# Gated attention and mixture of experts on eight cores: the last score chunk in two 16-bit halves, query weights in two transfers, another order of the down projection

**Trace summary.** The page is one execution under the profiler, slowest core; times in us unless marked ns, Lnnn a source line. Parts: engine busy times, 40 slices in busy tenths (PEclk is TensorE's granted clock), DMA queues, the critical chain, the costliest instruction groups (busy, mean ns, idle before and its releaser), DMA issues.

```text
span 48.0 us, 1172 instructions; the slowest of 8 cores (47.5 to 48.0 us)
## 1 busy us (share of the span) xinstructions
PE 42.3 (88%) x421; PEld 31.1 (65%) x421; DVE 32.7 (68%) x87; ACT 33.5 (70%) x76; POOL 22.7 (47%) x39
## 2 busy tenths in 40 slices
PE   2999988999979999957999999999999999983900
PEld 0333227889449776917787878999999668942800
DVE  2125494499699999899797979797321287889420
ACT  0664078699999999996999999979594254990000
POOL 4770000130157979799699999970800024027000
PEclk9999999999999999999999999999999999999996
DMA  0498740399979820000000000000000000000001
GB/s 0 94 228 80 208 188 0 58 317 312 250 183 313 316 82 14 0 0 0 0 0 0 0 20 0 7 0 14 0 0 0 0 0 0 0 0 0 0 0 55
DMA packets 1525, 3.29 MB, mean 68 GB/s; under 512 B 176, under 2 KB 880, under 8 KB 1520
## 3 DMA queue, kind: packets, MB, share of 16 engines
q1 hardware_dynamic: 1232, 3.05, 22.7%
q10 hardware_dynamic: 288, 0.17, 2.2%
HBM read 3.16 MB, written 0.07 MB: 67 GB/s over the span
## 4 chain that ended last, share of the span: by engine, by line
PE 42%; ACT 24%; DVE 13%; DMA 9%; issue 4%; POOL 3%; SPq 1%; DVEq 0%; POOLq 0%; ACTq 0%
PE ps L263 17%; DMA cs<-in_ctx 9%; PE ps L325 6%; ACT p L534 5%; PE ps L317 4%; ACT ph L536 4%; ACT qa L517 4%; PE ps L362 3%; PE ps L364 3%; PE ps L360 3%; ACT L570 3%; ACT qb L522 2%; PE ps L376 2%; PE ps L357 2%; ACT zc L558 2%
## 5 line engine op out<-in xcount | busy, mean ns | idle before, releaser
L242 POOL TENSOR_TENSOR pl<-p,ph 128x512 f16<-128x512 f32 x14 | 16.0, 1157 | 3.4 <-ACT ph L536 2.9
L694 DVE TENSOR_REDUCE mx<-ps 128x2 f16<-128x1024 f32 x8 | 9.8, 1225 | 0.7 <-PE ps L263 0.5
L534 ACT ACTIVATE p<-ps 128x512 f32<-128x512 f32 x16 | 9.6, 602 | 0.1
L536 ACT ACTIVATE ph<-ps 128x512 f16<-128x512 f32 x15 | 9.1, 606 | 0.0
L325 PE MATMUL ps<-qb,kb 65*128 65x256 f16 x32 | 6.1, 271 | 1.1 <-DVE qb L698 0.8
L235 POOL COPY qb<-qa 64x768 f16<-64x768 f16 (+1 forms) x3 | 2.2, 749 | 9.7 <-ACT qa L517 9.7
L263 PE MATMUL ps<-warm 128*16 128x512 f16 x14 | 5.9, 606 | 0.9 <-POOL warm L214 0.9
L362 PE MATMUL ps<-vm,ph 128*128 128x64 f16 x60 | 6.3, 195 | 0.0
L360 PE MATMUL ps<-vm,ph 128*128 128x65 f16 x60 | 6.3, 193 | 0.0
L364 PE MATMUL ps<-vm,pl 128*128 128x65 f16 x60 | 6.3, 192 | 0.0
L317 PE MATMUL ps<-qa,ka 128*128 128x256 f16 x32 | 6.1, 272 | 0.0
(11 more groups left out here) (127 smaller groups left out, 84.4 us busy)
## 6 DMA issues: line engine op xcount, KB each, us to landing
wof<-in_wof SPq DMA_DIRECT2D x1, 768.0 KB, 8.0
wgus<-in_wgus SPq DMA_DIRECT2D x1, 580.0 KB, 9.0
wq<-in_wq SPq DMA_DIRECT2D x1, 512.0 KB, 5.9
wf<-in_wf SPq DMA_DIRECT2D x1, 512.0 KB, 4.8
cs<-in_ctx SPq DMA_DIRECT2D x2, 128.0 KB, 3.4
wd<-in_wd SPq DMA_DIRECT2D x1, 256.0 KB, 8.4
pars<-in_par ACTq DMA_DIRECT2D x1, 103.0 KB, 4.5
xs<-in_x ACTq DMA_DIRECT2D x1, 64.0 KB, 2.8
```

Of the source, the lines that this page charges most:

```text
L242: nc.gpsimd.tensor_tensor(pl[:, n % PSLOTS, :], p32[:, n % PSLOTS, :], ph[:, n % PSLOTS, :], ALU.subtract).then_inc(pl_ready, 1)
L534: last = nc.scalar.activation(p32[:, n % PSLOTS, :], bank_of(n), ACT.Exp, scale=SM_SCALE)
L536: last = nc.scalar.activation(ph[:, n % PSLOTS, :], bank_of(n), ACT.Exp, scale=SM_SCALE)
L694: nc.vector.tensor_reduce(mx[:, hs], bM, AX_X, ALU.max).then_inc(mx_ready, 1)
```

**Timings so far.**

| what | value |
|---|---|
| median of 3 runs | 50.41 us (50.08 to 50.44) |
| the profiled execution | 50.15 us, span of its slowest core 48.0 us |
| busy, share of the span | TensorE 88%, ScalarE 70%, VectorE 68%, GpSimd 47% |
| shares of the chain that ended last | TensorE 42%, ScalarE 24%, VectorE 13%, DMA 9% |
| mean granted TensorE clock, cores 0 to 7 | 0.982 to 1.000 |
| last warm-up matmul ends | 6.75 us |
| second context half on the chain | 4.28 us from 1.15 us |
| feed-forward matmuls, first half, begin | 14.47 us |
| exponentials of chunk 15 (`p32` alone) | 33.34 us, 0.60 us long |

**Computes.**

```
x1  = x + tanh(g0) * attn(layernorm(x), ctx)
out = x1 + tanh(g1) * moe(layernorm(x1))

attn(x, ctx):                     # x: 4 x 256 x 128, ctx: 4 x 512 x 128
    xn, cn = ln(x), ln(ctx)
    q = xn @ Wq                   # 16 heads of 64, scaled by 1/8
    k, v = cn @ Wkv               # one key and one value head of 64 for all
    o = softmax(q @ k.T) @ v      # per head
    return o @ Wo + (silu(gate) * h) @ Wff2      # h, gate = xn @ Wff1

moe(x):
    scores = sigmoid(x @ gate_w.T)                 # 8 experts in 4 groups
    keep 2 groups by their summed biased scores, then the best 4 experts
    w = chosen scores, normalised, times 2.5
    routed = sum_e w_e * (silu(x @ Wg_e) * (x @ Wu_e)) @ Wd_e
    return routed + (silu(x @ Wg_s) * (x @ Wu_s)) @ Wd_s
```

**Modification.** Chunk 15 now has a 16-bit high from ScalarE like the others, its low is subtracted on VectorE, and `v32` and its preparation are gone. The products of the last unit are made in four passes, highs and lows of its two chunks, with three units of the output projection between them. The query weights load in two transfers, columns for the first batch of heads and then, behind the second context half, the rest; the feed-forward weights wait for the second. In the down projection the first half of the routed experts comes ahead of the shared expert.

```
--- before.py
+++ after.py
@@ -36,8 +36,7 @@
     CHUNKS = 2 * UNITS
     CT = JT // 2
 
-    SPLIT = CHUNKS - 1
-    DVE_LOWS = (CHUNKS - 3,)
+    DVE_LOWS = (CHUNKS - 3, CHUNKS - 1)
...
@@ -195,9 +194,13 @@
             for half in range(2):
                 ts = slice(half * CT, (half + 1) * CT)
                 sp.dma_start(cs[:, ts, :], c_t[:, ts, :]).then_inc(ld_c[half], 16)
-            sp.dma_start(wq[:, :], wq_d).then_inc(ld_q, 16)
-
-            sp.wait_ge(ld_q, 16)
+            q0 = 2 * P
+            sp.dma_start(wq[:, 0:q0], wq_d[:, 0:q0]).then_inc(ld_q[0], 16)
+
+            sp.wait_ge(ld_c[1], 16)
+            sp.dma_start(wq[:, q0:], wq_d[:, q0:]).then_inc(ld_q[1], 16)
+
+            sp.wait_ge(ld_q[1], 16)
             sp.dma_start(wf1[:, :], wf1_d).then_inc(ld_f, 16)
             sp.dma_start(wof2[:, :, :], wof2_d.rearrange("p (k d) -> p k d", d=DIM)).then_inc(ld_o, 16)
             sp.dma_start(wgus[:, :], wgus_d).then_inc(ld_g, 16)
...
-            for n in range(SPLIT):
+            for n in range(CHUNKS):
                 if n not in DVE_LOWS:
                     pool.wait_ge(p_done, n + 1)
...
@@ -270,8 +273,10 @@
             def project_queries(i):
                 a, b = QBATCH[i]
                 if i == 0:
-                    pe.wait_ge(ld_q, 16)
+                    pe.wait_ge(ld_q[0], 16)
                     pe.wait_ge(xnT_ready, 1)
+                elif i == 1:
+                    pe.wait_ge(ld_q[1], 16)
                 elif i == 2:
                     pe.wait_ge(kb_ready, 1)
                 for u in range(a, b):
@@ -328,42 +333,55 @@
 
             def outputs(u):
 
-                o = b_o[u]
                 if u == UNITS - 2:
                     pe.wait_ge(mx_ready, UNITS)
                 elif u >= 1:
-                    pe.wait_ge(on_ready, min(u, UNITS - 2))
+                    pe.wait_ge(on_ready, u)
                 else:
                     pe.wait_ge(vl_ready, 1)
                     pe.wait_ge(ff_ready, 1)
-
-                tiles = list(range(JT)) if u < UNITS - 1 else list(range(CT, JT)) + list(range(CT))
-                for t in tiles:
-                    n = 2 * u + t // CT
-                    if t % CT == 0:
-                        if n >= SPLIT:
-                            pe.wait_ge(v32_ready, 2)
-                            pe.wait_ge(p_done, n + 1)
-                        elif n in DVE_LOWS:
-                            pe.wait_ge(pl_dve, DVE_LOWS.index(n) + 1)
-                        else:
-                            pe.wait_ge(pl_ready, n + 1 - sum(m < n for m in DVE_LOWS))
+                for j in range(2):
+                    output_lows_wait(2 * u + j)
+                    for t in range(j * CT, (j + 1) * CT):
+                        for h in range(2):
+                            output_highs(u, t, h, first=(t == 0 and h == 0))
+                            last = output_lows(u, t, h, end=(t == JT - 1))
+                last.then_inc(o_done, 1)
+
+            def output_lows_wait(n):
+                if n in DVE_LOWS:
+                    pe.wait_ge(pl_dve, DVE_LOWS.index(n) + 1)
+                else:
+                    pe.wait_ge(pl_ready, n + 1 - sum(m < n for m in DVE_LOWS))
+
+            def output_highs(u, t, h, first):
+                n, c0 = 2 * u + t // CT, (t % CT) * 2 * P + h * P
+                nc.tensor.matmul(b_o[u][:, h * OW:(h + 1) * OW], ph[:, n % PSLOTS, c0:c0 + P], vm[:, t, 0:OW],
+                                 start=first, stop=False, skip_group_check=True)
+                nc.tensor.matmul(b_o[u][:, h * OW:h * OW + DH], ph[:, n % PSLOTS, c0:c0 + P], vm[:, t, OW:VW],
+                                 start=False, stop=False, skip_group_check=True)
+
+            def output_lows(u, t, h, end):
+                n, c0 = 2 * u + t // CT, (t % CT) * 2 * P + h * P
+                return nc.tensor.matmul(b_o[u][:, h * OW:(h + 1) * OW], pl[:, n % PSLOTS, c0:c0 + P], vm[:, t, 0:OW],
+                                        start=False, stop=end, skip_group_check=True)
+
+            def last_highs(j):
+                u = UNITS - 1
+                if j == 0:
+                    pe.wait_ge(on_ready, UNITS - 2)
+                pe.wait_ge(p_done, 2 * u + j + 1)
+                for t in range(j * CT, (j + 1) * CT):
                     for h in range(2):
-                        c0 = (t % CT) * 2 * P + h * P
-                        ones = slice(h * OW, (h + 1) * OW)
-
-                        first, end = (t == tiles[0] and h == 0), (t == tiles[-1])
-                        if n >= SPLIT:
-                            nc.tensor.matmul(o[:, ones], p32[:, n % PSLOTS, c0:c0 + P], v32[:, t % CT, :],
-                                             start=first, stop=False, skip_group_check=True)
-                            continue
-                        nc.tensor.matmul(o[:, ones], ph[:, n % PSLOTS, c0:c0 + P], vm[:, t, 0:OW],
-                                         start=first, stop=False, skip_group_check=True)
-                        nc.tensor.matmul(o[:, h * OW:h * OW + DH], ph[:, n % PSLOTS, c0:c0 + P], vm[:, t, OW:VW],
-                                         start=False, stop=False, skip_group_check=True)
-                        last = nc.tensor.matmul(o[:, ones], pl[:, n % PSLOTS, c0:c0 + P], vm[:, t, 0:OW],
-                                                start=False, stop=end, skip_group_check=True)
-                last.then_inc(o_done, 1)
+                        output_highs(u, t, h, first=(t == 0 and h == 0))
+
+            def last_lows(j):
+                u = UNITS - 1
+                output_lows_wait(2 * u + j)
+                for t in range(j * CT, (j + 1) * CT):
+                    for h in range(2):
+                        last = output_lows(u, t, h, end=(t == JT - 1))
+                return last
 
             def transpose_output(u):
                 pe.wait_ge(on_ready, u + 1)
@@ -447,9 +465,14 @@
             u = UNITS - 1
             block_feed_forward(range(FF_EARLY, FT))
             transpose_output(u - 2)
-            outputs(u)
+            last_highs(0)
+            block_output(range(0, 2))
+            last_highs(1)
+            last_lows(0)
+            block_output([2])
+            last_lows(1).then_inc(o_done, 1)
             transpose_output(u - 1)
-            block_output(range(0, u - 2))
+            block_output(range(3, u - 2))
             pe.wait_ge(ld_g, 16)
             pe.wait_ge(centre_set, 1)
             mm(b_wr[:, 0:I + E], centre[:, :], wgus[:, C_UP + EI:C_UP + EI + I + E]).then_inc(wr_done, 1)
@@ -495,13 +518,13 @@
             pe.wait_ge(sel_ready, 1)
             mm(b_sel[:, 0:P], sel[:, 0:P], ident[:, :]).then_inc(sel_done, 1)
             pe.wait_ge(ld_d, 32)
-            for p in range(EP):
-                if p == 0:
+            for half in range(2):
+                pe.wait_ge(hc_ready, half + 1)
+                for p in range(half * PAIRS, (half + 1) * PAIRS):
+                    last = mm(b_d[:, 0:DIM], hcT[:, p, :], wd[:, p, :], start=(p == 0), stop=(p == EP - 1))
+                if half == 0:
                     pe.wait_ge(hs_ready, 1)
                     mm(b_so[:, 0:DIM], hsT[:, :], wds[:, :]).then_inc(so_done, 1)
-                if p % 2 == 0:
-                    pe.wait_ge(hc_ready, p // 2 + 1)
-                last = mm(b_d[:, 0:DIM], hcT[:, p, :], wd[:, p, :], start=(p == 0), stop=(p == EP - 1))
             last.then_inc(d_done, 1)
 
         @block.scalar
@@ -531,10 +554,8 @@
                 act.wait_ge(s_done, n + 1)
                 if n >= PSLOTS:
                     act.wait_ge(o_done, (n - PSLOTS) // 2 + 1)
-                last = nc.scalar.activation(p32[:, n % PSLOTS, :], bank_of(n), ACT.Exp, scale=SM_SCALE)
-                if n < SPLIT:
-                    last = nc.scalar.activation(ph[:, n % PSLOTS, :], bank_of(n), ACT.Exp, scale=SM_SCALE)
-                last.then_inc(p_done, 1)
+                nc.scalar.activation(p32[:, n % PSLOTS, :], bank_of(n), ACT.Exp, scale=SM_SCALE)
+                nc.scalar.activation(ph[:, n % PSLOTS, :], bank_of(n), ACT.Exp, scale=SM_SCALE).then_inc(p_done, 1)
 
             def gates_tanh(half):
 
@@ -714,6 +735,12 @@
                 nc.vector.scalar_tensor_tensor(ffT[:, 2 * half:2 * half + 2, :], h, 0.5, ag[:, half, :, :], ALU.mult,
                                                ALU.mult).then_inc(ff_ready, 1)
 
+            def lows(n):
+                dve.wait_ge(p_done, n + 1)
+                dve.wait_ge(o_done, (n - PSLOTS) // 2 + 1)
+                nc.vector.tensor_tensor(pl[:, n % PSLOTS, :], p32[:, n % PSLOTS, :], ph[:, n % PSLOTS, :],
+                                        ALU.subtract).then_inc(pl_dve, 1)
+
             query_lows(0)
             dve.wait_ge(ka_ready, 1)
             nc.vector.tensor_tensor(kb[0:DH, :], b_k[0:DH, :], ka[0:DH, :], ALU.subtract).then_inc(kb_ready, 1)
@@ -729,20 +756,13 @@
                     row_of_maxima(u + 1)
                 if u + 2 < UNITS:
```

(19 more changed lines are left out.)

**Predicted.** From about 22 us on, the chain of waits was taken to lie mostly on TensorE. Gains of 0.45 + 0.3 + 0.2 = 0.95 us gave 49.45 us, predicted as 49.5, 8 times in 10 between 49.0 and 50.0 us.

**Outcome.** The kernel now needs 0.83% less time.

The kernel after took 49.87 us in the median of 9 runs (49.70 to 50.06); beside it the kernel before took 50.35 us (50.08 to 50.64). The ratio is 0.9917, with a 95% interval of 0.9894 to 0.9940: 0.42 us faster, where 0.95 us had been forecast. The profiled execution took 49.82 us.

What follows compares the result with a forecast made beforehand.

Steps and rivals of the forecast that it cites:

- the new exponentials and lows are ready in time: End of attention: new eviction and VectorE's lows (0.68 us) ready near 35.3 us, before TensorE asks near 35.6.
- The load of ScalarE's table: End of attention: ScalarE's table load slips 0.6 us, to about 36.3 us, still ahead of its reader.
- 0.45 us forecast: End of attention: gain counted after replacing 0.84 us of 32-bit passes by about 0.37 us of 16-bit matmuls.
- change no sum: End of attention: six output projection passes move ahead of the transpose at 35.66 us, into waiting, without altering any sum.
- The 0.107 us per pass: End of attention: price of each 32-bit pass, from eight in 0.84 us and twelve later ones in 1.29 us.
- the four routed passes run early: Down projection: half the eight passes run at once, the last ends near 45.3 us instead of 45.60, saving 0.3 us.
- 0.2 us, capped by the warm-up matmuls: Start: gain counted; warm-ups hold TensorE until 6.75 us, which caps the gain near 0.4 us.
- The forecast mechanism: Start: with 128 KB of query weights behind it instead of 512 KB, the second context half may land 0 to 0.8 us earlier.
- The danger named: Feed-forward: weights requested late end at 16.2 us, TensorE stands 1.8 us; slower by over 1% was given 0.05.
- The 50.9 us stated for it: Whole kernel: time if the feed-forward weights come late and ScalarE gives back more than was won.
- the three terms: End of attention 0.45 us, down projection 0.3 us and start 0.2 us, all counted as gains.

**Why the sum was half right: the order of the down projection lost time, and passes between matmuls of another kind cost more.**

**The main cause of the gain: the last chunk in 16 bits.** The change makes the last chunk's products in 16 bits instead of 32 and moves six passes of the output projection in between. With this part alone the kernel took 49.93 us beside 50.32 us before, ratio 0.9915 against 0.9917 for the whole change. The prediction had the mechanism: TensorE is what the end of attention waits for, so 32-bit passes turned into 16-bit matmuls are time saved, and the new exponentials and lows are ready in time (the lows end at 35.03 us on the slowest core, and TensorE uses them from 35.56 us on). The load of ScalarE's table did not slip by the 0.6 us that was forecast: the new exponentials filled time in which ScalarE had been idle. The size was off: 0.45 us forecast, 0.28 us measured, from the transpose just ahead of the last unit to `x1`, the step that adds attention to the input (3.93 us before, 3.65 after, alike on every core). The term that failed is the one said to "change no sum", the six moved passes. These six and six others that stay behind them took 1.29 us in one row before, and 0.53 + 0.30 + 0.62 = 1.45 us in three rows after: 0.16 us more, for two more entries from 16-bit matmuls into 32-bit passes. With the six moved passes in one block the stretch fell to 3.57 us: one entry less, 0.08 us less. The transpose of the last unit took 0.15 us instead of 0.11; why is open. The 0.107 us per pass was misread, too, though no sum hangs on it: the row of twelve holds ten passes 0.11 us apart and two of only 72 columns. The price of an entry could be read before the change: two passes behind 16-bit matmuls took 0.30 us there.

**The main cause of the miss: the down projection.** The prediction held that the four routed passes run early, while TensorE otherwise waits, and save 0.3 us. They did start early, 0.56 us behind the start of their products' multiplication instead of 1.06, and the end still came 0.09 us later: from `x1` to the output step 7.68 us instead of 7.59, on all cores. The step that failed priced the ten passes alike and gave the reordering no cost. A change between products on 128 rows and the shared expert's product on 64 rows costs 0.19 us. Before, the shared expert stood first, behind idle time, and only the way out of it was on the path. Now it stands between two groups on 128 rows, and both ways are: it began 0.61 us behind the first pass, and the second group 0.42 us behind it. With its 64 missing rows filled with zeros, and two small memsets near the start as the only other work, these were 0.52 and 0.23 us, the stretch from `x1` to the output step fell to 7.34 us, 0.34 us less, and the kernel took 49.66 us beside 50.24 us. With the old order back, on 64 rows, the stretch was 7.59 us again.

From 7.59 to 7.34 are 0.25 us, nearly the forecast 0.3 us, but most of them are not the order's: the zeros also take away the one crossing of the old order. Without it the old order would take about 7.40 us (an estimate, 7.59 less 0.19), and the new order would be worth some 0.06 us. The old order with the rows filled was not run. The Trainium skill, TensorEngine Tiling (Array Packing), Key Properties, says that changing the tiling mode drains TensorE, and the page lists 64 rows by 128 columns as a mode of its own; the trace fits this, with 0.19 us at each crossing, but no run shows the drain itself.

**The start: sized about right, with another limit behind it.** The prediction counted 0.2 us, capped by the warm-up matmuls. With the query weights in one transfer again the kernel took 50.05 us, ratio 0.9960 against 0.9917. The split is worth 0.35 us in the mean of the cores and 0.16 us on the slowest, which is what counts. The forecast mechanism is there: the second half of the context landed at 3.78 to 4.80 us on the eight cores, and before at 3.65 to 5.43 us. Part of it was missed: the split also takes away a wait for the query weights themselves, which TensorE kept for 0.7 to 1.4 us on three cores of the kernel before. What is left on five of the eight cores is the end of the warm-ups, and that differs from core to core. The danger named, feed-forward weights that come too late, was priced too high: the second part of the query weights landed in 3.5 us on the slowest core, not 5.9, and only on one core did TensorE wait for the feed-forward weights, 0.58 us instead of 1.8. (The 50.9 us stated for it do not follow from that wait either: 49.45 and 1.8 make 51.25.)

**Together.** 0.28 us for the attention part, 0.16 us for the start and 0.09 us lost at the end make 0.35 us; 0.42 us was measured, with an interval of 0.30 to 0.53 us. In the time of the slowest core, the start and the new order of the down projection together gave nothing that can be told from zero. The times alone do not split the gain finely: with the new order and one transfer the ratio was 0.9960, with the old order and one transfer 0.9915, 0.2 us apart, where the stretch gives 0.09 us and the two intervals overlap. The time of 49.87 us lies between the 49.0 and 50.0 us that were given, but only because that range reached so far up: of the three terms, one had the wrong sign.

**What to carry to other kernels.**

On TensorE, reckon a change of order by the crossings it makes, not only by its passes: here a product on 64 rows between products on 128 cost 0.19 us on the way in and again on the way out, and each entry into 32-bit passes from 16-bit matmuls 0.08 us. Filling the missing rows with zeros was worth more here (0.34 us of the stretch) than the reordering itself. Where the slowest of several cores sets the time, ask what makes one core late: a gain of the mean core may be twice that of the slowest.

**What the hardware showed that was not expected.**

**The warm-ups differ by a quarter.** The same 14 matmuls took 4.73 to 5.90 us on the eight cores of the kernel after. In the run with the shared expert on 128 rows, core 3 had these two rows in its timeline:

```profile
0.89 6.14 PE L266 MATMUL ps<-warm 128*16 128x512 f16 x14 [0.89 <-POOL warm L217]
...
14.26 0.60 ACT L558 ACTIVATE p<-ps 128x512 f32<-128x512 f32 x1
```

and core 1 these:

```profile
0.89 4.95 PE L266 MATMUL ps<-warm 128*16 128x512 f16 x14 [0.89 <-POOL warm L217]
...
13.08 0.60 ACT L558 ACTIVATE p<-ps 128x512 f32<-128x512 f32 x1
```

The warm-ups differ by 1.19 us, the first exponentials by 1.18 us. On all eight cores of that run the start of the first exponential is the length of the warm-ups and 8.12 to 8.19 us more: there they alone decide who is late. In the kernel after this holds on five cores (8.12 to 8.13 us); on the three whose input rows landed last (3.97 to 4.23 us) it is 8.38 to 8.79 us.

**The cores differ in when the clock rises.** On core 3 of the run just shown all fourteen warm-ups start about 0.43 us apart; on core 1 the last five start 0.22 us apart. The late core with 11 warm-ups stayed at the slow pace much longer. This is a stretch of it (us of the stretch, then busy time of PE, PEld, DVE, ACT and POOL with their counts, granted clock, DMA share, GB/s):

```profile
8.00:9.00 1.00, 1.00 (x6) 0.91 (x5) 0.48 (x1) 0.29 (x1) 0.00 (x0) 1.00 0.00 0
```

The row reads 1.00, full speed, while passes take well over half as long again as on core 5. But the trace has no record of the clock there: its first one, of full speed (2.4 GHz), begins at 10.20 us on this core and at 4.59 us on core 5, and ahead of it the row only prints its default. The pace of TensorE changes where the record begins. The passes of 256 columns start 0.43 us apart on core 3, up to 10.17 us, and 0.22 us apart on core 5 from 8.10 us on, as at half and at full clock (1.2 and 2.4 GHz). In the kernel after the record begins at 4.03 us on core 5, with the shortest warm-ups (4.73 us), and at 6.41 us on core 3, with the longest (5.90 us).

The Trainium skill, TensorE: Matmul & The Clock Gate, What's actually happening, says that the array runs at half its clock by default until activity releases it, and that the point of the change varies from run to run. The trace agrees: the record of the full clock begins at 4.03 to 6.41 us on the eight cores of the kernel after.

That fewer warm-ups are a lottery for the slowest core rests on one profile and four times, and where the best number lies between 11 and 14 was not tried.
